# Attention start-up: transposing raw x, two products with the identity, and h0 added between the scaled rows

### What does this kernel compute?

```python
n = (x - mean(x)) / sqrt(var(x) + 1e-5)            # 4096 x 128, row by row
f1, f2 = n @ a[:128], n @ a[128:]                  # one number a row each
e = leaky_relu(f1 + f2.T, 0.2)
U = softmax(where(adj > 0, e, -9e15), axis=1)      # 4096 x 4096
prop_u = U @ n
rowsum = sum(0.5 * U * U, axis=1)
...                                                # feat from n, prop_u, rowsum
pu = U @ feat
out = c1 * even(pu, feat, rowsum) + (1 - c1) * (c0 * odd(feat, pu) + (1 - c0) * h0)
x = x + out
```

### Which lines change?

TensorE transposes x itself, group by group as it is loaded, instead of the normalised `xf`; f1 and f2 are corrected afterwards with the row mean, the reciprocal deviation and the sums of `a` (a product of `a` with ones). The maximum of f2 goes through a product with the identity that spreads it over the partitions, and a reduction on VectorE, instead of GpSimd's `partition_all_reduce`; the first f1 row is spread the same way instead of going through DRAM. The square root on ScalarE and the scaling of h0 stand later in ScalarE's order. GpSimd adds h0 to group g of x after the first-pass scaled rows of group g, no longer ahead of all of them. So x is stored later, at load 14, and the buffers in x are used from load 14 on, not from load 8 on. In block 0 the hi and lo rows come after the masks.

```diff
-        slot = [i % 4 if 8 <= i < NG * NQ - 4 else i % 2 for i in range(len(LOADS))]
+        slot = [i % 4 if SPARED <= i < NG * NQ - 4 else i % 2 for i in range(len(LOADS))]   # SPARED = 14
 sync:
-                f1_group(0)
                 f1_group(1)
-                sp.wait_ge(s_res, NG)
-                sp.dma_start(x_kept, x[:, :, :]).then_inc(s_saved, 16)
                 for i in range(EARLY + 2, NG * NQ):
                     if i % NQ == 6 and i // NQ >= 1:
                         f1_group(i // NQ + 1)
+                    if i == SPARED:
+                        sp.wait_ge(s_res, NG)
+                        sp.dma_start(x_kept, x[:, :, :]).then_inc(s_saved, 16)
                     load(i)
 gpsimd:
+                nc.gpsimd.memset(ones, 1.0).then_inc(s_ones, 1)
+                pool.wait_ge(s_w, 1)
                 pool.wait_ge(s_xn, NG)
+                pool.wait_ge(s_xnT, NG)
                 pool.wait_ge(s_h0s, 1)
-                for g in range(NG):
-                    nc.gpsimd.tensor_tensor(tiles(x, g), tiles(x, g), h0[:, g * TPG:(g + 1) * TPG, :], ALU.add).then_inc(s_res, 1)
-                pool.wait_ge(s_fmax, 1)
-                nc.gpsimd.partition_all_reduce(fall[:, :], fmax[:, :], P, RMAX).then_inc(s_fall, 1)
-                pool.wait_ge(s_w, 1)
...
-                for k in range(2):
-                    for g in range(NG):
-                        scaled_rows(k, g)
+                for g in range(NG):
+                    scaled_rows(0, g)
+                    nc.gpsimd.tensor_tensor(tiles(x, g), tiles(x, g), h0[:, g * TPG:(g + 1) * TPG, :], ALU.add).then_inc(s_res, 1)
+                for g in range(NG):
+                    scaled_rows(1, g)
 scalar:
-                core.rstd_scalar(1)
-                act.wait_ge(s_h0, 16)
-                act.wait_ge(s_cf, 1)
-                nc.scalar.activation(h0, h0, ACT.Copy, scale=cf[:, 1:2]).then_inc(s_h0s, 1)
                 for g in range(NG):
...
                     nc.scalar.copy(xnt[g % 2], flat[g % TPG].rearrange("p (t f) -> p t f", f=P)).then_inc(s_xnc, 1)
+                    if g == 3:
+                        core.rstd_scalar(1)
+                act.wait_ge(s_h0, 16)
+                act.wait_ge(s_cf, 1)
+                nc.scalar.activation(h0, h0, ACT.Copy, scale=cf[:, 1:2]).then_inc(s_h0s, 1)
+                act.wait_ge(s_f1b, 1)
+                A.tick(nc.scalar.copy(f1g[:, 0, :], flat[2]))
...
-                    if kg == 0:
+                    if kg == 0 and q:
                         hi_rows(0, q)
...
                     compare(n)
+                    if n == 0:
+                        hi_rows(0, 0)
 tensor:
-                    pe.wait_ge(s_xn, g + 1)
+                    pe.wait_ge(s_x[g // 2], 16)
...
-                        mm = nc.tensor.transpose(flat[g % TPG][:, k * P:(k + 1) * P], xf[:, g * TPG + k, :], core.id32[:, :])
+                        mm = nc.tensor.transpose(flat[g % TPG][:, k * P:(k + 1) * P], x[:, g * TPG + k, :], core.id32[:, :])
...
+                    if g == 0:
+                        pe.wait_ge(s_ones, 1)
+                        nc.tensor.matmul(flat[TPG + 1][:, 0:2], ones, a2[:, :], start=True, stop=True).then_inc(s_asum, 1)
                 pe.wait_ge(s_f1, 1)
+                for t in range(TPG):
+                    mm = nc.tensor.matmul(flat[2][:, t * P:(t + 1) * P], f1[:, t:t + 1].to_broadcast([P, P]), core.id32[:, :],
+                                          start=True, stop=True)
+                mm.then_inc(s_f1b, 1)
+                pe.wait_ge(s_fmax, 1)
+                nc.tensor.matmul(flat[3][:, 0:P], fmax[:, :].to_broadcast([P, P]), core.id32[:, :], start=True, stop=True).then_inc(s_fall, 1)
 vector:
+                dve.wait_ge(s_asum, 1)
+                V.tick(nc.vector.tensor_copy(asum[:, :], flat[TPG + 1][:, 0:2]))
                 done = 0
                 while done < EARLY:
                     edge(done)
                     done += 1
                 dve.wait_ge(s_fs, NG)
                 fb = flat[TPG][:, 0:2 * NT].rearrange("p (t c) -> p t c", c=2)
-                V.tick(nc.vector.tensor_copy(f1[:, :], fb[:, :, 0]))
-                V.link(nc.vector.tensor_copy(f2[:, :], fb[:, :, 1]))
+                for k, f in ((1, f2), (0, f1)):
+                    V.link(nc.vector.scalar_tensor_tensor(out=z[:, :], in0=core.mean[:, :], scalar=asum[:, k:k + 1], in1=fb[:, :, k],
+                                                          op0=ALU.mult, op1=ALU.subtract))
+                    V.link(nc.vector.scalar_tensor_tensor(out=f[:, :], in0=z[:, :], scalar=-1.0, in1=core.rstd[:, :],
+                                                          op0=ALU.mult, op1=ALU.mult))
+                    if k:
+                        nc.vector.tensor_reduce(fmax[:, :], f2[:, :], AX, ALU.max).then_inc(s_fmax, 1)
                 dve.sem_inc(s_f1, 1)
-                nc.vector.tensor_reduce(fmax[:, :], f2[:, :], AX, ALU.max).then_inc(s_fmax, 1)
...
+                dve.wait_ge(s_fall, 1)
+                V.link(nc.vector.tensor_reduce(fall[:, :], flat[3][:, 0:P], AX, ALU.max))
...
-                    if kg == 0:
+                    if kg == 0 and q:
                         lo_rows(0, q)
...
                     mask2(n)
+                    if n == 0:
+                        lo_rows(0, 0)
```

More of the change, by code:

```diff
@@ L28 @@
 AX = mybir.AxisListType.X
-RMAX = bass.bass_isa.ReduceOp.max
 P = 128
@@ L1064, in attention_and_experts @@
 def attention_and_experts(core, io, f1_row, x_kept, x_rows, y_tok):
-    nc, x, V, G, sem = core.nc, core.x, core.V, core.G, core.sem
+    nc, x, V, A, G, sem = core.nc, core.x, core.V, core.A, core.G, core.sem
     RING = 4
@@ L1076, in attention_and_experts @@
     TURNS = (85, 101)
+    SPARED = 14
     W = (P + 2, P)
@@ L1098, in attention_and_experts @@
         f1t = num[0:NT, 0, 0:P]
+        ones = acc[:, 0, 0:P]
+        asum = sb("asum", [P, 2])
         temp = sb("temp", [P, 5])
@@ L1141, in attention_and_experts @@
         s_f1, s_f1T, s_f1s, s_f1d = sem("f1_ready"), sem("f1_transposed"), sem("f1_rows_copied"), sem("f1_in_dram")
-        s_fmax, s_fall, s_z = sem("f2_max_of_partitions"), sem("f2_max"), sem("exponents_ready")
+        s_fmax, s_fall, s_z = sem("f2_max_of_partitions"), sem("f2_maxima_spread"), sem("exponents_ready")
+        s_ones, s_asum, s_f1b = sem("all_ones_ready"), sem("a_summed"), sem("f1_of_group_0_spread")
         s_exp = sem("exponentials_ready")
@@ L1353, in compare @@
                         act.wait_ge(s_m1, n - 1)
-                    if q == 0:
-                        act.wait_ge(s_f1g[kg % 2], (kg // 2 + 1) * 16)
+                    if n == 0:
+                        A.wait()
+                    elif q == 0:
+                        act.wait_ge(s_f1g[kg % 2], (kg // 2 + kg % 2) * 16)
                     for i in range(CJ):
@@ L1527, in _ @@
                 fb = flat[TPG][:, 0:2 * NT].rearrange("p (t c) -> p t c", c=2)
-                V.tick(nc.vector.tensor_copy(f1[:, :], fb[:, :, 0]))
-                V.link(nc.vector.tensor_copy(f2[:, :], fb[:, :, 1]))
+                for k, f in ((1, f2), (0, f1)):
[5 more added lines that the diff above has]
+                        nc.vector.tensor_reduce(fmax[:, :], f2[:, :], AX, ALU.max).then_inc(s_fmax, 1)
                 dve.sem_inc(s_f1, 1)
-                nc.vector.tensor_reduce(fmax[:, :], f2[:, :], AX, ALU.max).then_inc(s_fmax, 1)
                 V.tick(nc.vector.tensor_scalar(steep[:, :], f2[:, :], STEEP, None, ALU.mult))
+                dve.wait_ge(s_fall, 1)
+                V.link(nc.vector.tensor_reduce(fall[:, :], flat[3][:, 0:P], AX, ALU.max))
                 dve.wait_ge(s_f1T, 1)
                 nc.vector.tensor_copy(f1t, flat[0][0:NT, 0:P]).then_inc(s_f1s, 1)
-                dve.wait_ge(s_fall, 1)
                 V.tick(nc.vector.tensor_scalar(nfall[:, 0:1], fall[:, :], -1.0, None, ALU.mult))
```

### What does the profiler show before the change?

How to read it: one execution, slowest core, us unless ns; L and a number is a source line. 1 busy time by engine, 2 the same in 40 slices (tenths; PEclk the granted TensorE clock), 3 DMA queues, 4 the chain that set the end, 5 groups by cost and what they waited for, 6 DMA issues and landing times. The chain is left out here.

```text
span 1286.7 us, 38176 instructions
## 1 busy us (share of the span) xinstructions
PE 1015.6 (79%) x14777; PEld 945.7 (74%) x14777; DVE 1038.5 (81%) x2134; ACT 765.5 (59%) x1374; POOL 412.2 (32%) x429
## 2 busy tenths in 40 slices
PE   4389999999999998837999337999991124899991
PEld 4389999999999997835888326888881013688881
DVE  6499888988789888866788589999996766688885
ACT  3477777876868894614666257777761223566650
POOL 3441111110100054477666304000003677766500
PEclk9999999999999999967999767999995557999996
DMA  6578757865177235612322376889941323322105
GB/s 261 182 296 312 284 193 283 330 238 182 43 272 271 76 109 198 219 48 88 116 80 72 97 284 247 360 354 372 361 161 34 111 79 90 114 85 81 48 15 164
DMA packets 61572, 231.89 MB, mean 180 GB/s; under 512 B 11758, under 2 KB 24348, under 8 KB 40552
## 3 DMA queue, kind: packets, MB, share of 16 engines
q1 hardware_dynamic: 52328, 212.79, 45.3%
q0 software_dynamic: 9088, 16.94, 3.9%
HBM read 206.16 MB, written 25.35 MB: 180 GB/s over the span
## 5 line engine op out<-in xcount | busy, mean ns | idle before, releaser
L1474 PE MATMUL banks<-rowops,m 128*128 128x130 f16 (+1 forms) x8192 | 475.3, 220 | 36.6 <-DVE m L1584 36.6
L1474 PEld LDWEIGHTS banks<-rowops,m 128*128 128x128 fp8e4 x8192 | 472.6, 97 | 38.3 <-issue 27.4
L1358 ACT ACTIVATE pos<-f1g,col_steep 128x512 fp8e4<-128x512 f32 x512 | 321.3, 712 | 52.4 <-DVE m L1578 52.2
L1923 PE MATMUL agg<-ry,ah 128*128 128x258 f16 x1024 | 174.6, 276 | 16.5 <-ACT accg L1830 9.7
L1923 PE MATMUL agg<-ry,al 128*128 128x129 f16 x1024 | 173.9, 221 | 0.0
L1824 ACT ACTIVATE ah<-adjg 128x2048 f16<-128x2048 f32 x64 | 122.1, 1913 | 46.9 <-PE agg L1923 46.9
L1863 DVE TENSOR_TENSOR al<-adjg,ah 128x2048 f16<-128x2048 f32 x64 | 144.8, 2319 | 4.8 <-ACT ah L1824 4.0
L802 ACT ACTIVATE h32b<-banksb,b1b 128x256 f32<-128x256 f32 x220 | 92.2, 471 | 66.4 <-PE banksb L900 66.4
L1923 PEld LDWEIGHTS agg<-ry,ah 128*128 128x128 f16 x1024 | 100.7, 98 | 32.2 <-issue 11.3
L1923 PEld LDWEIGHTS agg<-ry,al 128*128 128x128 f16 x1024 | 100.9, 99 | 0.0
L1305 POOL TENSOR_TENSOR vd<-xf,col_wd 128x512 f32<-128x512 f32 x16 | 20.8, 1302 | 233.1 <-DVE xf L1632 186.4
(11 more groups left out here) (364 smaller groups left out, 1735.9 us busy)
## 6 DMA issues: line engine op xcount, KB each, us to landing
adj<-in_adj SPq DMA_DIRECT2D x70, 1024.0 KB, 5.6
adjg<-in_adj SPq DMA_DIRECT2D x64, 1024.0 KB, 6.9
x<-in_adj SPq DMA_DIRECT2D x26, 1024.0 KB, 7.0
adj<-x_rows SPq DMA_DIRECT2D x39, 130.0 KB, 2.3
xgb<-x_rows SPq DMA_DIRECT2D x39, 130.0 KB, 2.3
wfb<-in_L_ffn_W SPq DMA_DIRECT2D x18, 256.0 KB, 3.3
f1g<-f_row SPq DMA_DIRECT2D x16, 256.0 KB, 4.7
rowops<-in_L_ffn_W SPq DMA_DIRECT2D x16, 256.0 KB, 2.7
```

The lines of the kernel that those rows point to most:

```text
L1358: ins = nc.scalar.activation(pos[:, n % 2, i, :], f1g[:, kg % 2, :], ACT.Sigmoid, bias=steep[:, jt:jt + 1], scale=STEEP, saturate=False)
L1474: mm = nc.tensor.matmul(sums_of(kg, t, o), m[:, n % RING, j, t * P:(t + 1) * P], operand(k, q, j, o, h), start=first, stop=last, skip_grou ...
L1923: mm = nc.tensor.matmul(bank[t][:, 0:W if part else 2 * W], (ah, al)[part][:, q % RING, jt % CJ, t * P:(t + 1) * P], ry[:, jt, 0, :] if pa ...
```

### How fast was the old version?

| what | value |
|---|---|
| median of 3 runs | 1288.2 us (1287.99 to 1292.19) |
| profiled execution, its own time | 1288.4 us |
| its span | 1286.7 us |
| busy: TensorE, VectorE, ScalarE, GpSimd | 1015.6, 1038.5, 765.5, 412.2 us |
| the attention's products (L1474) | 8192 of them, 475.3 us |
| first of these products starts at | 59.64 us |
| TensorE busy in 60 to 68, 68 to 76, 76 to 84, 84 to 92 us | 8.00, 5.33, 6.66, 6.66 us |
| TensorE busy in each 8 us from 92 to 132 us | 8.00 us |
| VectorE busy in each 8 us from 60 to 100 us | 8.00 us |

### Faster or slower?

Slower: a run takes 1.4% more time than it did.

The changed kernel takes 1306.8 us (median of 4 runs, 1302.58 to 1312.43) against 1290.0 us (the three runs of the table above and a fourth of 1291.81): a ratio of 1.0145, 95% interval 1.0123 to 1.0167. It is slower by some 17 us, beyond the stated range.

What follows compares the result with a forecast made beforehand. TensorE, gapless from 92 us, was the bound, so masks for first-pass blocks 5 to 10 counted, VectorE pacing before. 5.4 us gained, 7 lost to additions and 3 to 5 to the store gave +4 to +7: 1293.5 us, range 1285 to 1300.

Steps and rivals of the forecast that it cites:

- Direction: Whole kernel: slower at 0.58, within 0.3% at 0.24, faster at 0.18.
- The start-up, 5.4 us gained by the first block: Before TensorE's first block: partition reduction gone, scaled rows at 45.2, first block at 54 instead of 59.6, 5.4 us gained.
- The additions, 1.4 us a block or 7 us by block 5: First-pass blocks: h0 additions between GpSimd's scaled rows slow VectorE about 1.4 us a block, 7 us over five.
- The store, a wait of 3 to 5 us on TensorE: Load queue: the 8.7 us store of x ahead of load 14 makes TensorE wait 3 to 5 us at block 10.
- The sum given: Whole kernel: start-up gain, additions and store together make it 4 to 7 us slower.

### Why was the prediction wrong?

**The main cause.** GpSimd's additions of h0 were moved from a stretch before the first block into the blocks, and since x can be stored and reused only when they are done, the store and two of the four load buffers came late as well. With these three put back and the new start-up kept, the kernel took 1286.3 us, 0.9993 of the time before (0.9975 to 1.0011); so as far as the runs can tell the whole of the loss lies in them, and none of it in the transposes of raw x or the products with the identity. Put in one after the other they read: late buffers alone 1.0042 (1.0021 to 1.0063), with the store at load 14 as well 1.0100 (1.0059 to 1.0141), with the additions between the scaled rows too, which is the change, 1.0145 (1.0123 to 1.0167). That is 0.5, 0.6 and 0.45% on a start-up worth -0.07%, or about 6, 7.5 and 6 us. The intervals are wide beside the steps, from the late buffers on each overlaps the next, and the changed kernel was timed apart from the others, so neither the sizes nor their order are settled. That each of the three costs time rests on more than these steps: for the buffers the intervals with and without do not touch, and for the additions and the store the traces show what they do, below.

**Direction: right.** It was said that slower blocks and the store would outweigh the gain at the start.

**The start-up, 5.4 us gained by the first block: wrong in size.** (The two starts that were given, 59.6 and 54, differ by 5.6.) The square root after ScalarE's fourth copy, the edges in front of f1 and f2, weights no earlier than before (46.6 against 45.5 us) and scaled rows right behind them: all this came. But the first block started at 57.8, not 54, a gain of 1.8 us, and by block 1 (64.84) nothing was left. The first scaled rows came 1.5 us later than forecast (46.73 against 45.2), and from them to the first block it took 11.1 us where 8.8 were forecast. The step that failed took VectorE's work after the weights at its old durations. GpSimd now worked beside it, and eight operand instructions of 32 elements took 7.0 us instead of 1.8. With the additions, the store and the buffers put back they took 5.0 us, and the first block came 9.3 us after the weights instead of 11.2; with GpSimd besides held back until the eight were done they took 1.8 us again, but the first block still came 9.6 us after the weights: the stretching went to the masks and the edge. So the 4.5 us by which GpSimd had begun late were partly time in which VectorE had been left alone.

**The additions, 1.4 us a block or 7 us by block 5: the mechanism right, the size somewhat too large.** The blocks took 6.31 us instead of 5.23, so 1.08 a block, 5.4 over five. From the first block to block 5 the kernel did lose 7.0 us, from 1.8 ahead to 5.1 behind (1.5 to 2 had been forecast), but with the additions put back it lost 1.6 there too; that the loss came to 7 is luck.

The Trainium skill, page "SBUF — State Buffer", section "Who interferes with whom", says that VectorE and GpSimd share a pair of SBUF ports which one instruction holds until it ends, while the other is blocked, if the VectorE instruction runs in a mode that uses both ports, or reads two SBUF inputs while the GpSimd instruction reads SBUF. The traces agree: beside GpSimd's multiplications of 1.03 us a cast of 32 elements took 1.10 us instead of 0.24, a stretch of 0.86 us, near the length of one GpSimd instruction.

**The store, a wait of 3 to 5 us on TensorE: the right place, half the size.** VectorE waited 10.3 us for edge 14 and TensorE stood for 8.1. The step that failed priced the store by its 8.7 us in a quiet stretch; among loads it took 12.8. It also left out that edge 14 and a mask, 1.9 us, stand between the landing of load 14 and block 10. And it put the whole delay down to the load's wait for the store: with no load waiting for the store, load 14 went out 12 us earlier and its edge started at 113.95 instead of 116.87 us, only 3 us earlier, and TensorE still stood for 5.7. With 64 KB stored in place of 2 MB, and the load still waiting for it, VectorE waited 3.6 us and TensorE stood for 0.5. So the 2 MB in the stream made most of the hole. Not all of VectorE's 10.3 us is the store's: with the store and the additions put back and only the buffers late it waited 3.45 us for the same edge, and TensorE did not stand. The sum also left out what followed: after the pause TensorE's clock fell to the lower level, which cost 2.7 us over the next blocks.

**What was left out altogether: the late buffers.** The diff showed that the two buffers in x would serve from load 14 instead of load 8, and the prediction passed over it. In the kernel before VectorE takes 2.34 us a block from block 8 on while TensorE takes 3.76, so it gets ahead, and that lead pays later for the extra work at the end of each group. Two of its edges there, before:

```profile
93.27 1.21 DVE L1519 TENSOR_SCALAR kept<-adj 128x2048 fp8e4<-128x2048 f32 x1
...
95.61 1.21 DVE L1519 TENSOR_SCALAR kept<-adj 128x2048 fp8e4<-128x2048 f32 x1
```

With the additions and the store put back and these buffers alone late, the loads did not keep up with 2.34 us: VectorE waited 1.3 and 3.5 us, which TensorE did not notice then, and TensorE stood 0.8, 1.7 and 1.0 us at blocks 15, 16 and 24, where the kernel before runs without a gap. That a smaller lead is what lets these gaps open is the reading of the traces; only the buffers differed between this kernel and the one with all three put back, and the time by 1.0042 against 0.9993. In the changed kernel itself the store's hole came first, and of these gaps only 0.2 us at block 16 and 1.0 at block 24 are left, so the 6 us need not be the buffers' share there.

The sum given was 4 to 7 us; 17 came, from a start-up 3.6 us too good, a store some 4 us too cheap, additions 1.6 us too dear, and the clock and the buffers missing. In the profiled execution of the changed kernel 5.1 us had gathered at block 5, 14.2 at block 10 and 17 at block 16, behind the low clock.

### What carries over to other kernels?

Before work is moved off an idle stretch, list what waits for its end: here eight small additions carried a 2 MB store and half the load buffers with them, and by the medians these two cost some 13 us and the additions 6. Price a transfer in the stretch into which it goes, not where it stood alone, and look beyond the block that has to wait: an engine that lost its lead can pay at a later burst. And an engine that starts earlier is not a gain by itself, when what runs beside it shares something with it.

### What did the runs show of the hardware that was not expected?

GpSimd's `partition_all_reduce` cost far more than its 0.38 us: it started 4.4 us after its input, and the first ordinary multiplication after it 4.5 us after its weights. Without it that multiplication started 0.15 us after its weights, and 0.14 us with the additions put back ahead of it, so the late start was not theirs. Two products and a reduction took its place, and between the ready partition maxima and the ready maximum passed 3.3 us (40.63 to 43.95), of which the spreading of f1, which stands first on TensorE, took most.

Not every VectorE instruction is stretched by GpSimd. With the additions put back ahead of the scaled rows (and the store and the buffers as before), they ran beside the computation of f1 and f2:

```profile
41.19 0.19 DVE L1554 TENSOR_REDUCE fmax<-col_f 128x1 f32<-128x32 f32 x1
41.29 0.24 DVE L1549 SCALAR_TENSOR_TENSOR col_z<-mean,asum,banks 128x32 f32<-128x32 f32 x1
41.57 0.81 DVE L1551 SCALAR_TENSOR_TENSOR col_f<-col_z,rstd 128x32 f32<-128x32 f32 x1
42.53 1.06 DVE L1556 TENSOR_SCALAR col_steep<-col_f 128x32 f32<-128x32 f32 x1
```

The reduction (0.19) and the combination with one input from PSUM (0.24) kept the times that they had with GpSimd idle (0.19 and 0.24); the combination of two SBUF tiles went from 0.19 to 0.81 and the scaling from 0.18 to 1.06 us. This agrees with the line that the Trainium skill draws in the page "SBUF — State Buffer", section "Who interferes with whom": a second SBUF input, or a mode that takes both ports.
